# A perceiver block: the order of products behind the attention loop, and the gate behind the first expert

## The edit

Behind the loop, the own heads' four products come first, with one start flag for the bank, while the accumulators are being copied; then two fillers, then the context products. The bias product of Wo moves from behind the transposes of o_sb to ahead of them. KEEP_UP goes from 8, 8 to 2, 2 in the first two places. In each expert block, hidden(0) comes ahead of the gate product, ScalarE takes the gate's exponential between the first expert's Relu and its copy, and VectorE splits the first expert after the softmax and the second after the weights. The transposition of the weights and the b2 product come after hidden(3) and hidden(4), and the b2 sum is added at the fourth expert. Four operations with a column as scalar become two-tensor operations with the column broadcast.

```diff
--- before.py
+++ after.py
@@ -32,7 +32,7 @@
 SAFE = 60.0
 RING = 4
 WARM_UP = 24
-KEEP_UP = 8, 8, 4, 18, 24
+KEEP_UP = 2, 2, 4, 18, 24
 QUARTERS = 2
 
 
@@ -521,8 +521,6 @@
             for l in range(2):
                 act.wait_ge(xnT_in_psum, l + 1)
                 act.activation(latT[:].rearrange("p c n -> p (c n)"), bank[2][:, 0:DL], ACT.Copy).then_inc(xnT_ready, 1)
-                act.wait_ge(logits_max, l + 1)
-                act.activation(g_e[:], bank[3][:, 0:E], ACT.Exp, bias=g_max[:, 0:1]).then_inc(gate_exp, 1)
                 for e in range(E):
                     n = l * E + e
                     if e >= 2:
@@ -533,6 +531,9 @@
                         last = act.activation(hT[:, n % 2, c], bank[6 + n % 2][:, c * P:(c + 1) * P], ACT.Relu,
                                               bias=b1T[l][:, e * HC + c:e * HC + c + 1])
                     last.then_inc(h_ready, 1)
+                    if e == 0:
+                        act.wait_ge(logits_max, l + 1)
+                        act.activation(g_e[:], bank[3][:, 0:E], ACT.Exp, bias=g_max[:, 0:1]).then_inc(gate_exp, 1)
                     wait_count(act, y_in_psum, n - 1)
                     act.wait_ge(h_ready, n + 1)
                     act.activation(h_hi[n % 2], hT[:, n % 2], ACT.Copy).then_inc(h_hi_ready, 1)
@@ -740,12 +741,13 @@
                 dve.wait_ge(gate_exp, l + 1)
                 link(dve.tensor_reduce(g_max[:, 1:2], g_e[:], AX_X, ALU.add))
                 link(dve.reciprocal(g_max[:, 2:3], g_max[:, 1:2]))
-                link(dve.tensor_scalar(p, g_e[:], g_max[:, 2:3], None, ALU.mult))
+                link(dve.tensor_tensor(p, g_e[:], g_max[:, 2:3].broadcast_to([P, E]), ALU.mult))
+                split_h(l * E)
 
                 link(dve.tensor_reduce(g_max[:, 0:1], p, AX_X, ALU.max))
                 link(dve.scalar_tensor_tensor(out=cand, in0=p, scalar=g_max[:, 0:1], in1=rank[:], op0=ALU.is_equal, op1=ALU.mult))
                 link(dve.tensor_reduce(g_max[:, 1:2], cand, AX_X, ALU.max))
-                link(dve.tensor_scalar(first, cand, g_max[:, 1:2], None, ALU.is_equal))
+                link(dve.tensor_tensor(first, cand, g_max[:, 1:2].broadcast_to([P, E]), ALU.is_equal))
                 if l == 0:
                     dve.tensor_tensor(wgt[:], first, p, ALU.mult).then_inc(wgt_ready, 1)
                 else:
@@ -754,28 +756,29 @@
                     link(dve.tensor_reduce(g_max[:, 1:2], rest, AX_X, ALU.max))
                     link(dve.scalar_tensor_tensor(out=cand2, in0=rest, scalar=g_max[:, 1:2], in1=rank[:], op0=ALU.is_equal, op1=ALU.mult))
                     link(dve.tensor_reduce(g_max[:, 2:3], cand2, AX_X, ALU.max))
-                    link(dve.tensor_scalar(second, cand2, g_max[:, 2:3], None, ALU.is_equal))
+                    link(dve.tensor_tensor(second, cand2, g_max[:, 2:3].broadcast_to([P, E]), ALU.is_equal))
                     link(dve.tensor_tensor(w_a, first, second, ALU.add))
                     link(dve.tensor_tensor(w_b, w_a, p, ALU.mult))
                     link(dve.tensor_tensor(g_max[:, 3:4], g_max[:, 0:1], g_max[:, 1:2], ALU.add))
                     link(dve.reciprocal(g_max[:, 2:3], g_max[:, 3:4]))
-                    dve.tensor_scalar(wgt[:], w_b, g_max[:, 2:3], None, ALU.mult).then_inc(wgt_ready, 1)
-                split_h(l * E)
-                dve.wait_ge(wgtT_in_psum, l + 1)
-                dve.tensor_copy(wgtT[:], bank[4][0:E, 0:P]).then_inc(wgtT_ready, 1)
-
+                    dve.tensor_tensor(wgt[:], w_b, g_max[:, 2:3].broadcast_to([P, E]), ALU.mult).then_inc(wgt_ready, 1)
+                dve.wait_ge(wgt_ready, l + 1)
                 split_h(l * E + 1)
-                dve.wait_ge(b2_in_psum, l + 1)
-                link(dve.tensor_tensor(x_cur[l + 1][:], bank[5][:, 0:DL], x_cur[l][:], ALU.add))
                 for e in range(E):
                     n = l * E + e
                     dve.wait_ge(y_in_psum, n + 1)
                     last = dve.scalar_tensor_tensor(out=x_cur[l + 1][:], in0=bank[n % 2][:, 0:DL], scalar=wgt[:, e:e + 1],
-                                                    in1=x_cur[l + 1][:], op0=ALU.mult, op1=ALU.add)
+                                                    in1=x_cur[l + (e > 0)][:], op0=ALU.mult, op1=ALU.add)
                     last.then_inc(y_added, 1)
+                    if e == 1:
+                        dve.wait_ge(wgtT_in_psum, l + 1)
+                        dve.tensor_copy(wgtT[:], bank[4][0:E, 0:P]).then_inc(wgtT_ready, 1)
                     if e + 2 < E:
                         split_h(n + 2)
                     dve.wait_ge(y_added, n + 1)
+                    if e == 3:
+                        dve.wait_ge(b2_in_psum, l + 1)
+                        link(dve.tensor_tensor(x_cur[l + 1][:], bank[5][:, 0:DL], x_cur[l + 1][:], ALU.add))
 
 
         @block.tensor
@@ -897,24 +900,25 @@
             run_steps(pe, step, 3, LOOP_FIRST, LOOP_END, LAST)
 
 
-            keep_up(KEEP_UP[0])
             pe.wait_ge(v_own_ready, 2)
             for h in range(H):
-                o = bank[7][:, h * (DH + 1):(h + 1) * (DH + 1)]
-                pe.matmul(o, e_own[:, h * P:(h + 1) * P], v_own[:, h], start=True, stop=False)
-                if h == 0:
-                    pe.wait_ge(uT_ready, 2)
+                pe.matmul(bank[7][:, h * (DH + 1):(h + 1) * (DH + 1)], e_own[:, h * P:(h + 1) * P], v_own[:, h],
+                          start=(h == 0), stop=False, skip_group_check=True)
+            keep_up(KEEP_UP[0])
+            pe.wait_ge(uT_ready, 2)
+            for h in range(H):
                 for c in range(2):
-                    last = pe.matmul(o, uT[:, c, h * P:(h + 1) * P], wv[:, c, h], start=False, stop=(c == 1))
+                    last = pe.matmul(bank[7][:, h * (DH + 1):(h + 1) * (DH + 1)], uT[:, c, h * P:(h + 1) * P], wv[:, c, h],
+                                     start=False, stop=(c == 1), skip_group_check=True)
             last.then_inc(heads_in_psum, 1)
+            pe.wait_ge(small_loaded, 16 * SMALL)
+            pe.matmul(bank[4][:, 0:DL], ones_row[:], bo_row[:], start=True, stop=False)
             keep_up(KEEP_UP[1])
             pe.wait_ge(o_ready, 1)
             for c in range(CL):
                 last = turn(bank[2][:, c * P:(c + 1) * P], o_sb[:, c * P:(c + 1) * P])
             last.then_inc(oT_in_psum, 1)
             keep_up(KEEP_UP[2])
-            pe.wait_ge(small_loaded, 16 * SMALL)
-            pe.matmul(bank[4][:, 0:DL], ones_row[:], bo_row[:], start=True, stop=False)
             pe.wait_ge(oT_ready, 1)
             pe.wait_ge(w_loaded["woT"], 16)
             for c in range(CL):
@@ -927,13 +931,8 @@
                 for c in range(CL):
                     last = turn(bank[2][:, c * P:(c + 1) * P], lat[0][:, c * P:(c + 1) * P])
                 last.then_inc(xnT_in_psum, 1)
-                if l == 0:
-                    pe.matmul(bank[3][:, 0:E], ones_row[:], bg_row[:], start=True, stop=False)
+                pe.wait_ge(experts_loaded[l], 16 * 8)
                 pe.wait_ge(xnT_ready, l + 1)
-                for c in range(CL):
-                    last = pe.matmul(bank[3][:, 0:E], latT[:, c], wg[l][:, c], start=(l == 1 and c == 0), stop=(c == CL - 1))
-                last.then_inc(logits_in_psum, 1)
-                pe.wait_ge(experts_loaded[l], 16 * 8)
 
                 def hidden(e):
                     n = l * E + e
@@ -956,18 +955,24 @@
                     last.then_inc(y_in_psum, 1)
 
                 hidden(0)
+                if l == 0:
+                    pe.matmul(bank[3][:, 0:E], ones_row[:], bg_row[:], start=True, stop=False)
+                for c in range(CL):
+                    last = pe.matmul(bank[3][:, 0:E], latT[:, c], wg[l][:, c], start=(l == 1 and c == 0), stop=(c == CL - 1))
+                last.then_inc(logits_in_psum, 1)
                 hidden(1)
                 expert(0)
-
-                pe.wait_ge(wgt_ready, l + 1)
-                turn(bank[4][0:E, 0:P], wgt[:]).then_inc(wgtT_in_psum, 1)
                 hidden(2)
-                pe.wait_ge(wgtT_ready, l + 1)
-                pe.matmul(bank[5][:, 0:DL], wgtT[:], b2[l][:], start=True, stop=True).then_inc(b2_in_psum, 1)
                 for e in range(1, E):
                     expert(e)
                     if e + 2 < E:
                         hidden(e + 2)
+                    if e == 1:
+                        pe.wait_ge(wgt_ready, l + 1)
+                        turn(bank[4][0:E, 0:P], wgt[:]).then_inc(wgtT_in_psum, 1)
+                    if e == 2:
+                        pe.wait_ge(wgtT_ready, l + 1)
+                        pe.matmul(bank[5][:, 0:DL], wgtT[:], b2[l][:], start=True, stop=True).then_inc(b2_in_psum, 1)
 
 
 # ---- launch: one core; inputs and outputs as the reference has them ----
```

## The program it belongs to

```python
out = einsum('bhij,bhjd->bhid', softmax(mask(qn @ kn.T)), v)      # context and own keys together
x = x + out @ Wo.T + bo
for top_k in (1, 2):                                              # two blocks, E = 8 experts, hidden 512
    z = layernorm(x)
    gate = softmax(z @ Wg + bg)                                   # the second block has no bg
    h = relu(einsum('nd,edh->neh', z, W1) + b1)
    y = einsum('neh,ehd->ned', h, W2) + b2
    x = x + sum(weight_e(gate, top_k) * y_e)                      # zero for experts that are not chosen
```

## Where the time went without the edit

| | |
|---|---|
| median of 3 runs | 383.26 us (383.13 to 383.93) |
| the profiled execution's own time | 383.11 us |
| its span in the trace | 381.2 us |
| mean granted clock of TensorE | 0.996 of full speed |
| TensorE busy | 367.4 us (96%) |
| VectorE, ScalarE, GpSimd busy | 255.3, 292.8, 283.5 us (67%, 77%, 74%) |
| the loop's last product ends | about 307.2 us into the span |

### Its profile

How to read it: one execution, slowest core, us unless ns; L and a number is a source line. 1 busy time by engine, 2 the same in 40 slices (tenths; PEclk the granted TensorE clock), 3 DMA queues, 4 the chain that set the end, 5 groups by cost and what they waited for, 6 DMA issues and landing times. The chain is left out here.

```text
span 381.2 us, 8666 instructions
## 1 busy us (share of the span) xinstructions
PE 367.4 (96%) x2574; PEld 334.4 (88%) x2574; DVE 255.3 (67%) x753; ACT 292.8 (77%) x553; POOL 283.5 (74%) x281
## 2 busy tenths in 40 slices
PE   6689999999999999999999999999999999998996
PEld 5378998999999989989989999999999788997996
DVE  5988778777687686786787777777875424334532
ACT  1568888889889889888888888898897734784784
POOL 2787888888888888888888888888887340676374
PEclk9989999999999999999999999999999999999999
DMA  8444234544234443235501101011000000000000
GB/s 270 152 153 130 70 124 134 151 136 131 77 110 152 151 130 109 88 128 151 151 21 41 31 30 41 24 38 41 2 1 2 0 2 0 2 3 1 2 2 14
DMA packets 21317, 28.55 MB, mean 75 GB/s; under 512 B 1443, under 2 KB 16692, under 8 KB 21300
## 3 DMA queue, kind: packets, MB, share of 16 engines
q1 hardware_dynamic: 20432, 27.73, 24.1%
q10 hardware_dynamic: 868, 0.61, 0.5%
HBM read 28.20 MB, written 0.13 MB: 74 GB/s over the span
## 5 line engine op out<-in xcount | busy, mean ns | idle before, releaser
L579 DVE TENSOR_TENSOR e_lo<-e_f,e_hi 128x512 fp32r<-128x512 f32 x98 | 68.0, 694 | 71.3 <-ACT e_hi L441 65.9
L383 POOL TENSOR_TENSOR k_rs<-k_ms,minus_half 128x8 f32<-128x8 f32 x49 | 80.5, 1643 | 33.4 <-DVE k_ms L616 33.4
L448 ACT ACTIVATE e_f<-bank,bias 128x512 f32<-128x512 f32 x98 | 66.6, 680 | 13.3 <-PE bank L838 12.7
L441 ACT ACTIVATE e_hi<-e_f 128x512 fp32r<-128x512 f32 x98 | 61.8, 631 | 1.6
L838 PE MATMUL bank<-q_hi,kT_hi 128*128 128x256 f32 x196 | 55.4, 283 | 0.9 <-DVE q_lo L609 0.9
L387 POOL TENSOR_TENSOR kn<-k_sb,k_rs 128x512 f32<-128x512 f32 x49 | 51.1, 1044 | 6.5
L838 PE MATMUL bank<-q_lo,kT_hi 128*128 128x256 f32 x196 | 55.3, 282 | 0.0
L838 PE MATMUL bank<-q_hi,kT_lo 128*128 128x256 f32 x196 | 54.9, 280 | 0.2 <-DVE kT_lo L621 0.2
L480 ACT ACTIVATE x_hl<-xh 128x382 fp32r<-128x382 f32 x49 | 25.7, 524 | 35.3 <-DVE xh L631 34.7
L853 PE MATMUL bank<-wk_hi,xT 128*128 128x256 f32 x196 | 51.2, 284 | 1.2 <-ACT xT L475 1.2
L853 PE MATMUL bank<-wk_lo,xT 128*128 128x256 f32 x196 | 50.9, 282 | 0.0
(11 more groups left out here) (179 smaller groups left out, 964.0 us busy)
## 6 DMA issues: line engine op xcount, KB each, us to landing
x_in<-in_ctx SPq DMA_DIRECT2D x49, 192.0 KB, 2.4
w<-in_L_attn_W SPq DMA_DIRECT2D x8, 1024.0 KB, 5.9
w<-in_L_ffn_W SPq DMA_DIRECT2D x8, 1024.0 KB, 6.0
w<-in_wkvT SPq DMA_DIRECT2D x1, 512.0 KB, 4.3
w<-in_wlkvT SPq DMA_DIRECT2D x1, 512.0 KB, 5.7
w<-in_wqT ACTq DMA_DIRECT2D x1, 256.0 KB, 4.6
woT<-in_woT ACTq DMA_DIRECT2D x1, 256.0 KB, 6.2
x_nat<-in_x SPq DMA_DIRECT2D x1, 128.0 KB, 2.4
```

The source lines that it names most:

```text
L383: gp.tensor_tensor(k_rs[:], k_ms[:], minus_half[:, 0:2 * H], ALU.pow).then_inc(k_rs_ready, 1)
L441: act.activation(e_hi[:, j], e_f32[:, j], ACT.Copy).then_inc(e_hi_ready, 1)
L448: act.activation(e_f32[:, j], S_BANK[j][:], ACT.Exp, bias=b).then_inc(probs_ready, 1)
L579: dve.tensor_tensor(e_lo[:, j], e_f32[:, j], e_hi[:, j].bitcast(F32), ALU.subtract).then_inc(e_split, 1)
```

## Timing with the edit

About level: a run takes 0.27% more time than it did.

The changed kernel takes 384.24 us (median of 19 runs, 383.21 to 386.77) against 383.43 us for the kernel before (19 runs beside them). The ratio of the two sets of runs is 1.0027, 95% interval 1.0017 to 1.0038: 0.8 us slower by the medians and 1.0 us by the ratio, where 1.5 us faster was forecast. The profiled execution took 383.88 us, with a span of 382.0 us and a mean granted clock of 0.995.

A forecast was written before the change was run, and what follows sets the result against it. Behind the loop, one chain of TensorE, a short stop at another engine and TensorE again was taken to bound the span. Gains 0.65 + 0.5 + 0.15 + 0.2 = 1.5 us gave 381.8 us, 8 times in 10 between 381.1 and 382.8.

The forecast's parts named there:

- Heads and output product: Behind the loop: six fillers fewer save 0.65 us; the bias product, moved into the wait for o_sb, saves about 0.5 us.
- Fewer fillers might cost TensorE its clock: Around o_sb and oT: products to the first experts, some 4 us, take twice as long, about 386 us; slower overall 0.07.
- First expert block: Gate product behind hidden(0): first hidden product 0.45 us sooner, less the exponential's 0.27 us on ScalarE; net gain 0.15 us.
- the 0.2 us forecast: Second expert block, without the bias row: estimated gain of 0.2 us from the new order.
- the 0.35 us forecast: Both expert blocks together: gains of 0.15 us in the first and 0.2 us in the second.
- Broadcast columns lie off the path: Gate operations with broadcast columns: claimed to lie off the path, with no term in the sum.
- A longer gate ahead of the second split costs some tenths: Second block: VectorE's longer gate delays its second expert's split by some tenths of a us; called a milder miss.

## Afterwards

### Why the prediction was wrong

The change made the kernel slower (median 384.24 against 383.43 us; ratio 1.0027, interval 1.0017 to 1.0038), because in the second expert block it moved VectorE's work into the time of a GpSimd operation, which holds it up. An operation of the gate on 8 elements a row took 2.25 us instead of some 0.2 us. The split of the second expert stood behind it, and TensorE stood idle for 1.90 us. With nothing changed but GpSimd's start, put behind that split, the operation took 0.17 us, the idle time was gone and the kernel took 381.90 us, 1.5 us less than the kernel before: what had been forecast for the change.

Point by point:

- *Heads and output product, 0.65 + 0.5 us for taking six fillers and the bias product out of TensorE's path: right.* With this part alone the kernel took 382.30 against 383.36 us, and latT came 1.19 us earlier after the loop.
- *Fewer fillers might cost TensorE its clock, about 386 us: did not happen there.* The granted clock behind the loop was 1.00. It did fall, to 0.50 from 360 to 362 us, in the kernel with the new order and the four column operations in their old form, but behind the 1.9 us wait in the second block: a hidden layer's 16 products took 3.49 instead of 1.95 us. Runs of the changed kernel reach up to 386.77 us with mean granted clocks down to 0.987. A mean clock of 0.987 stands in three runs only, all of the two kernels with that wait; in the 27 runs of the kernel before it is 0.991 or more, and with GpSimd's start moved none of six runs was above 382.30 us. That the clock behind the wait makes the spread fits this, but no trace shows one of the longest runs.
- *First expert block, 0.15 us for putting the gate product behind hidden(0), less the exponential's time on ScalarE: wrong in sign, small.* About 0.14 us of the gain was lost there. The exponential between Relu and the copy was not what counted. Ahead of latT the bias row of the gate had lain in a wait; behind hidden(0) it holds TensorE for 0.31 us, and the gate product for 0.54 us; both stand ahead of the first expert, which waits for TensorE. In the second block, which has no bias row, the first expert came 0.43 us earlier, twice the 0.2 us forecast. Together the two made 0.29 us of the 0.35 us forecast: that their sum came out is luck.
- *Broadcast columns lie off the path: not so, but their form made no difference that the runs show.* All four stand ahead of the second split, which TensorE waits for; with the old form in the same order the kernel took 384.34 us, and the last operation 2.09 us.
- *A longer gate ahead of the second split costs some tenths: the step that failed.* The delay of the second block's second split was named as a risk, but without GpSimd: the sum put it at nothing, and "some tenths" is what a few operations of VectorE at 0.2 us each would add. The longer gate by itself added nothing: with GpSimd's start alone moved, the split began 49.1 us behind the loop's last product, against 49.2 us in the kernel before. In the changed kernel it began at 51.2, so the 2 us are GpSimd's hold. In the kernel before, GpSimd stood idle from 351.25 to 357.23 us; the gate ended at 354.67 and the split at 357.08, 0.15 us before GpSimd began. The change moved both against each other. The first expert ended sooner, so ScalarE and with it GpSimd came 1.10 us earlier (356.13); and the gate, begun behind hidden(0) and cut by the first split, was not done. Its last operation started 0.13 us after GpSimd and ended with it, at 358.51 against 358.50.

That it is the meeting that costs, whichever operation meets GpSimd, shows when the second expert's split is moved ahead of the gate's last six operations. Then a plain product of two tensors took 2.26 us and ended with GpSimd's operation (358.70 and 358.68); then the third expert's split met the next one, took 2.73 us and ended 0.55 us behind it. With this order the kernel took 383.78 us: the early split freed the second expert, and the third one waited.

The Trainium skill, "SBUF — State Buffer", section "SBUF: two separate sides", states that VectorE and GpSimd share one pair of SBUF ports as an exclusive lock held for a whole instruction, and that VectorE needs it for an operation in a mode that uses two ports, or, against a GpSimd operation that reads SBUF, for one with two SBUF inputs. The traces agree for the operations with two tensors in SBUF: 2.25 and 2.26 us beside GpSimd, 0.17 us without. The operation with a column as scalar, which has one tensor in SBUF, was held too (2.09 us); no run shows whether it ran in such a mode.

### What to carry to other kernels

A gain on one engine starts another engine's work earlier. Before moving small operations, look at what the other engine that shares something with them will be doing at the new time, and price a meeting at the rest of its operation (here up to 2.37 us), not at the length of the small one. Where a rival is named, its price wants the same care as the gain, above all if in the kernel before two operations missed each other by 0.15 us. The cure can be to delay the work that is not urgent: GpSimd's split, 1.2 us later against VectorE's operations, still came in time.

### What the runs showed of the hardware that was not expected

Held until GpSimd's operation on 128x1024 in SBUF ended were VectorE's two-tensor operations on SBUF, from 8 to 512 elements a row, and one 128x8 operation with a column as scalar (2.09 instead of 0.23 us). Not held beside the same GpSimd operation were a reciprocal (0.16 us) and the expert sums, which read one tensor from PSUM (0.47 us at 360.29, in the kernel with GpSimd's start moved). It also works the other way: an operation of GpSimd took 2.83 instead of 2.38 us behind a held split of VectorE. Which property of the operation with a scalar column makes it wait, no run shows.
